# The int8 weights' preparation moved from the last attention to the expert choice

## The chip, the cores and the metric

The kernel runs on one core of one Trainium2 chip. The metric is device time in microseconds (us) for one execution of the whole program. Within the core five instruction streams run side by side: TensorE (PE, with its weight loads as PEld), VectorE (DVE), ScalarE (ACT), GpSimd (POOL) and the queue of SyncE (SP) that issues DMAs. They wait for each other only through semaphores.

## The reference, cut to what matters

Eight layers run one after the other on x of 2 x 1024 tokens by 256. The change touches the last three: the expert choice (`L2_ffn`), a cross attention onto 2 x 77 context rows (`L3_xattn`) and an int8 feed forward (`L3_ffn`).

```python
# expert choice: each of 8 experts takes its 1024 best of the 2048 tokens
top_scores, sel = jax.lax.top_k(scores.T, CAPACITY)
routed = xt[token_idx] * top_scores.reshape(-1, 1)
h = silu(einsum('ecd,edh->ech', routed, w1)) * einsum('ecd,edh->ech', routed, w3)
out = zeros_like(xt).at[token_idx].add(einsum('ech,ehd->ecd', h, w2).reshape(-1, dim))

# int8 feed forward: weights are scaled by row, rounded and clipped
def _weight_fake_quant(w):
    scale = jnp.max(jnp.abs(w), axis=1, keepdims=True) / QMAX          # QMAX = 127
    return jnp.clip(_ste_round(w / scale), -QMAX - 1.0, QMAX) * scale
xq = _act_fake_quant(x, clip_x[0])
gate = einsum('bsh,ih->bsi', xq, _weight_fake_quant(w_gate))           # w_gate, w_up: 704 x 256
up = einsum('bsh,ih->bsi', xq, _weight_fake_quant(w_up))
h = _act_fake_quant(jax.nn.silu(gate) * up, clip_down[0])
return einsum('bsi,hi->bsh', h, _weight_fake_quant(w_down))            # w_down: 256 x 704
```

The weights do not depend on x, so their preparation can be done at any time before the feed forward.

## The kernel before, in words

`program` runs the layers as a list of stages, each with its own `Block`; between two blocks all engines meet. Every engine's order is written out by hand, so an engine that waits holds up all that stands behind it in its own list.

`choice_experts` (names `ch_`) works through 16 groups s of 512 tokens, two for each of the 8 experts. In a group PE does the first layer (`layer1`, four column blocks c, into PSUM pairs that it shares with the group's other blocks: block c = 2 may start only when DVE has taken block 0 with `ch_hid`, L2682), turns the next group's rows (`turn`, L2511) and does the second layer of the group before (`layer2`). DVE in group s does, in this order: at the start of an even group the one-hot table of a coming expert (`one_hot`, L2614) and the table of row numbers (`table`, L2619 to L2626); for each block the product `ch_hid` (L2682) and its low part (L2648); then the low part of the turned rows (L2638), `routed(s + 2)` (L2633, which waits until the rows of group s + 2 have been gathered), the low parts of the next expert's weights (L2643, two in an even group and one in an odd one), and the two output copies of group s - 1 (`take_output`, L2656). POOL issues four indirect DMAs that add a group's outputs (`add`, L2477, each pair after its output copy), and then four that gather a later group's rows (`gather`, L2467). SP loads the experts' weights, one expert ahead.

`narrow_attention` (names `L_` for both of its calls; the first and the last attention are the same code) runs over 16 tiles n of 128 tokens. Per tile PE turns the probabilities (L3319), computes the scores of tile n + 3 (L3310), turns the output of tile n - 1 (L3340, after DVE's addition into x, L3549), attends (L3330) and projects (L3347); scores are computed up to n = 12. DVE takes the scores with the mask (L3526, which frees the PSUM of the scores), finds the maxima (L3534), divides (L3539, L3543) and adds into x (L3549). POOL subtracts the maxima (L3472) and adds the bias (L3474). ACT does the exponentials and the copies out of PSUM.

`DownWeights` prepares the int8 weights in pieces. `load` issues five DMAs; `clear` is a memset on POOL; `step`, on DVE, has 14 pieces: steps 0 to 3 the row maxima of gate and up (L2763), 4 their scales (L2774, L2776), 5 and 6 the row maxima of down (L2768), 7 its scales, and a copy of them spread over 128 columns (`d_wide`, L2798), 8 to 11 the clips of gate and up (L2781, L2783), 12 and 13 those of down; `round`, on ACT, has 14 pieces (L2817, L2821). In the kernel before all of these sit in the last attention, which got the object as `a.down`: DVE does step n - 1 at the end of tile n (n = 1 to 14), ACT two roundings per tile for n = 5 to 11. `int8_feed_forward` (names `q_`) then turns the int8 weights on PE and reads `d_wide` there (L2948).

Of the kernel before, what the change touches and what calls it, by code (L numbers as in the profile page):

```python
# [18 lines left out]
P = 128  # L19
D = 256  # L20
KC = D // P
# [657 lines left out]
class Attention:  # L679


    def __init__(self, tag, wq, wk, wv, wo, bo, bq, bk, bv, mask, mask_is_bool, beside=None, constants=(), down=None):
# [3 lines left out]
        self.scale, self.constants, self.down = 16 ** -0.5, constants, down  # L686
# [1701 lines left out]
def choice_experts(nc, k, i):  # L2388
    with ExitStack() as ctx:
# [36 lines left out]
        y = sb("y", [P, 2, G, D])  # L2426

# [22 lines left out]
        @block.sync  # L2450
        def _(sp):
            for e in range(1, E):
                load_weights(sp, e)
            for n in range(2):
                sp.wait_ge(added[n], 16 * G * (GROUPS // 2))

        @block.gpsimd
        def _(pool):
# [11 lines left out]
            def add(s):  # L2470
                for half in range(2):
# [4 lines left out]
                    for u in (2 * half, 2 * half + 1):  # L2476
# [4 lines left out]
                           ).then_inc(lanes_ready, 1)  # L2481
            pool.wait_ge(choice_stored, 32)
# [79 lines left out]
        def _(act):  # L2562
# [27 lines left out]
            for s in range(GROUPS):  # L2590
                for c in range(CHC):
                    q = s * CHC + c
                    act.wait_ge(gu_psum, q + 1)
                    if q >= 2:
                        act.wait_ge(hid_ready, q - 1)
                    nc.scalar.activation(silu[:, q % 2, :], ps_gu(q)[0], ACT.Silu).then_inc(silu_ready, 1)  # L2596
                    if c:
                        hid_round(q - 1)
                hid_round(s * CHC + CHC - 1)
                if s + 1 < GROUPS:  # L2600
                    rows_hi(s + 1)
                e = s // TURNS + 1
                if e < E:
                    for m in ((0, 1) if s % TURNS == 0 else (2,)):
                        weight_hi(e, m)

        @block.vector
        def _(dve):
# [62 lines left out]
            for s in range(GROUPS):  # L2671
# [22 lines left out]
                if s:  # L2694
                    for half in range(2):
                        take_output(s - 1, half)
            for half in range(2):
                take_output(GROUPS - 1, half)
# [17 lines left out]
class DownWeights:  # L2716
# [7 lines left out]
    def allocate(self, ctx):  # L2724
        nc = self.nc

        def sb(name, shape, dt=F32):
            return ctx.enter_context(nc.sbuf_tensor("qw_" + name, shape, dt))

        sem = Semaphores(nc, ctx, "qw_")  # L2730
        self.wq, self.wdq = sb("wq", [P, 2, IC, D], BF16), sb("wdq", [P, KC, IH], BF16)
        self.w_scale, self.w_inv = sb("w_scale", [P, 2, IC]), sb("w_inv", [P, 2, IC])
        self.d_scale, self.d_inv, self.d_wide = sb("d_scale", [P, KC]), sb("d_inv", [P, KC]), sb("d_wide", [P, KC, P])
# [51 lines left out]
    def step(self, dve, step):  # L2785
# [8 lines left out]
        elif step == 7:  # L2794
            self.scales(dve, self.d_scale[:], self.d_inv[:], 7)
            dve.wait_ge(self.chain_sem, 8)
            for kc in range(KC):
                self.nc.vector.tensor_copy(self.d_wide[:, kc, :], self.d_scale[:, kc:kc + 1].broadcast_to([P, P])  # L2798
                                           ).then_inc(self.ready, 1)
# [8 lines left out]
    def finished(self, dve):  # L2808
        dve.wait_ge(self.ready, KC + 4 + KC)
# [23 lines left out]
def int8_feed_forward(nc, k, i, out, down):  # L2833
    with ExitStack() as ctx:  # L2834
# [4 lines left out]
        wq, wdq, w_scale, d_scale, d_wide = down.wq, down.wdq, down.w_scale, down.d_scale, down.d_wide  # L2839
        d_row, clip = sb("d_row", [P, D]), sb("clip", [P, 2])  # L2840
# [14 lines left out]
        rest_loaded, ident_ready, cleared = sem("rest_loaded"), sem("ident_ready"), sem("cleared")  # L2855
# [63 lines left out]
        def _(pe):  # L2919
# [25 lines left out]
            for c in range(IC):  # L2945
                turn(WD_TURN + c)
            for kc in range(KC):
# [196 lines left out]
def narrow_attention(nc, k, a, source):  # L3144
# [3 lines left out]
    with ExitStack() as ctx:  # L3148
# [11 lines left out]
        first, down = a.beside is not None, a.down  # L3160
        if down:
            down.begin(ctx)
# [55 lines left out]
        def _(sp):  # L3218
# [22 lines left out]
            if down:  # L3241
                down.load(sp)
# [145 lines left out]
        def _(act):  # L3388
# [42 lines left out]
            for n in range(NT):  # L3431
# [22 lines left out]
        def _(pool):  # L3454
            nc.gpsimd.memset(vbd[:], 0.0).then_inc(cleared, 1)
            if down:
                down.clear(pool)
# [19 lines left out]
        def _(dve):  # L3477
# [79 lines left out]
            for n in range(NT):  # L3557
# [8 lines left out]
                if down and 1 <= n <= down.STEPS:  # L3566
                    down.step(dve, n - 1)
# [9 lines left out]
            else:  # L3577
                next_statistics(NT - 1)
                dve.wait_ge(next_ready, NT)
                down.finished(dve)  # L3580


def program(nc, i, out):
    k = Shared()
    with ExitStack() as ctx:
        def sb(name, shape, dt=F32):
# [33 lines left out]
            lambda: choice_experts(nc, k, i),  # L3620
            lambda: down.allocate(late),
            lambda: narrow_attention(nc, k, Attention(
                tag="L3_", wq=i["L3_xattn_Wq"], wk=i["L3_xattn_Wk"], wv=i["L3_xattn_Wv"], wo=i["L3_xattn_Wo"],
                bq=i["L3_xattn_bq"], bk=i["L3_xattn_bk"], bv=i["L3_xattn_bv"], bo=i["L3_xattn_bo"],
                mask=i["mask_Bx1xSxS2_fk0"], mask_is_bool=False, down=down), k.choice_total),
# [61 lines left out]
```

## Time and profile before

| | |
|---|---|
| median of 3 runs | 1756.26 us (1755.68 to 1774.14) |
| profiled execution, its own time | 1769.39 us |
| its span, first to last instruction | 1767.6 us |
| mean granted clock of TensorE | 0.903 |
| PE busy over the span | 1469.9 us (83%) |
| DVE busy over the span | 1119.2 us (63%) |
| POOL busy over the span | 643.7 us (36%) |

The groups of the expert choice run from about 1199 to 1498 us after the span's start, the last attention from about 1509 to 1674, the int8 feed forward from there to the end. Times below are counted from the span's start. A busy share is an average over stages with different limits, so a stage is read from its own rows. The granted clock is a share of full speed: 1.00 is 2.4 GHz and 0.50 is 1.2 GHz, and a value between them is a stretch that had some of both.

### The profile page before, as it was taken

The page shows a single profiled execution, that of the slowest core. Times are in us where ns is not written, and L with a number is a line of the kernel's source. Part 1 is how long each engine was busy: PE and PEld are TensorE (multiplying, and loading weights), DVE is VectorE, ACT ScalarE, POOL GpSimd, SP SyncE. Part 2 cuts the span into 40 slices and gives each one's busy share as a digit, 9 for nine tenths or more (in the row PEclk, how much of TensorE's full clock was granted, in tenths as well). Part 3 has the DMA queues.
Part 4 walks back from the last instruction along what each step waited for, and adds up shares of the span by engine and source line. Part 5 has one row for each costly group of instructions (what it writes and reads, how often), then busy time and mean ns, then how long its engine had stood idle before and what let it go on. Part 6 is the DMA issues. An engine that isn't in the chain of part 4 may idle for free. (4 is left out here: it accounts for less than half of the span.)

```text
span 1767.6 us, 25197 instructions
## 1 busy us (share of the span) xinstructions
PE 1469.9 (83%) x9418; PEld 1234.3 (70%) x9418; DVE 1119.2 (63%) x2427; ACT 747.1 (42%) x1295; POOL 643.7 (36%) x438
## 2 busy tenths in 40 slices
PE   6997769998868999994889987638999998598854
PEld 4786558886658999993667766417888887377622
DVE  5875677975446767772565553575666654568678
ACT  3543535442116767761435332103333332245365
POOL 0561225566013555542122222122665655144200
PEclk9997879999869999997799998778999999789778
DMA  5000000000345677754100000412444533500001
GB/s 180 1 1 5 1 1 1 1 1 1 110 149 183 211 222 227 214 152 101 38 1 1 1 1 0 133 45 63 102 99 96 109 75 42 144 1 1 1 1 48
DMA packets 94063, 122.01 MB, mean 69 GB/s; under 512 B 12188, under 2 KB 79159, under 8 KB 93943
## 3 DMA queue, kind: packets, MB, share of 16 engines
q1 hardware_dynamic: 72823, 91.56, 16.0%
q0 software_dynamic: 21120, 28.85, 9.0%
q8 instruction: 76, 1.25, 0.3%
q14 instruction: 44, 0.36, 0.1%
HBM read 94.95 MB, written 25.43 MB: 68 GB/s over the span
## 5 line engine op out<-in xcount | busy, mean ns | idle before, releaser
L1194 POOL DMA_INDIRECT t_total<-t_y,t_index x46 | 99.7, 2167 | 138.8 <-DVE t_y L1315 128.8
L2477 POOL DMA_INDIRECT ch_total<-ch_y,ch_index x64 | 103.7, 1621 | 123.2 <-DVE ch_y L2656 108.3
L3472 POOL TENSOR_TENSOR L_s<-L_s,L_mx 128x1232 f32<-128x1232 f32 x32 | 77.3, 2417 | 147.7 <-DVE L_mx L3534 147.7
L2596 ACT ACTIVATE ch_silu<-ch_ps 128x512 f32<-128x512 f32 x64 | 38.3, 599 | 177.3 <-PE ch_ps L738 177.3
L736 PE MATMUL t_ps<-t_hT_hi,t_w_hi 128*128 128x256 f32 x368 | 106.8, 290 | 7.6 <-DVE t_w_lo L1303 6.0
L736 PE MATMUL ch_ps<-ch_hT_hi,ch_w_hi 128*128 128x512 f32 x256 | 103.9, 406 | 7.4 <-DVE ch_hid L2682 4.1
L736 PE MATMUL t_ps<-t_w_hi,t_act_hi 128*128 128x256 f32 x368 | 105.8, 288 | 0.0
L738 PE MATMUL t_ps<-t_hT_hi,t_w_lo 128*128 128x256 f32 x368 | 105.6, 287 | 0.0
L737 PE MATMUL t_ps<-t_hT_lo,t_w_hi 128*128 128x256 f32 x368 | 105.6, 287 | 0.0
L737 PE MATMUL t_ps<-t_w_lo,t_act_hi 128*128 128x256 f32 x368 | 104.0, 283 | 0.0
L738 PE MATMUL t_ps<-t_w_hi,t_act_lo 128*128 128x256 f32 x368 | 104.0, 283 | 0.0
L737 PE MATMUL ch_ps<-ch_hT_lo,ch_w_hi 128*128 128x512 f32 x256 | 102.7, 401 | 0.0
L738 PE MATMUL ch_ps<-ch_hT_hi,ch_w_lo 128*128 128x512 f32 x256 | 102.5, 400 | 0.0
L2682 DVE TENSOR_TENSOR ch_hid<-ch_silu,ch_ps 128x512 f32<-128x512 f32 x64 | 43.6, 686 | 87.3 <-ACT ch_silu L2596 86.4
L3330 PEld LDWEIGHTS L_ps<-L_vb,L_pT 128*128 128x128 f32 (+1 forms) x640 | 78.8, 202 | 14.2 <-ACT L_pT L3439 14.2
L3330 PE MATMUL L_ps<-L_vb,L_pT 128*128 128x51 f32 (+2 forms) x640 | 82.1, 287 | 7.3 <-ACT L_pT L3439 7.2
L2467 POOL DMA_INDIRECT ch_hg<-ch_rows,ch_index x64 | 69.9, 1092 | 33.3 <-issue 18.9
L417 PE MATMUL L_ps<-wk_vw,L_pT 128*128 128x256 f32 (+1 forms) x320 | 74.0, 387 | 7.6 <-DVE x L626 5.3
L3526 DVE TENSOR_TENSOR L_s<-L_ps,L_neg 128x616 f32<-128x616 f32 x64 | 48.1, 794 | 48.5 <-PE L_ps L3310 48.5
L1327 DVE TENSOR_TENSOR t_act_lo<-t_whole,t_act_hi 128x512 fp32r<-128x512 f32 x92 | 61.6, 689 | 26.5 <-ACT t_whole L1289 23.7
L736 PEld LDWEIGHTS t_ps<-t_hT_hi,t_w_hi 128*128 128x128 f32 x368 | 72.2, 196 | 8.1 <-issue 6.2
L1184 POOL DMA_INDIRECT t_hg<-t_rows,t_index x46 | 49.5, 1076 | 72.7 <-issue 71.1
(524 smaller groups left out, 4467.1 us busy)
## 6 DMA issues: line engine op xcount, KB each, us to landing
t_w_in<-in_L_ffn_w1T SPq DMA_DIRECT2D x23, 1024.0 KB, 4.9
t_w_in<-in_L_ffn_w2T SPq DMA_DIRECT2D x23, 1024.0 KB, 5.7
ch_w_in<-in_L_ffn_w SPq DMA_DIRECT2D x24, 512.0 KB, 4.3
x<-in_x SPq DMA_DIRECT2D x4, 512.0 KB, 4.6
t_total<-x SPq DMA_DIRECT2D x1, 2048.0 KB
t_rows<-t2d_h SPq DMA_DIRECT2D x1, 2048.0 KB
x<-t_total SPq DMA_DIRECT2D x1, 2048.0 KB, 8.2
tb_w<-in_L_xattn_w SPq DMA_DIRECT2D x2, 1024.0 KB, 9.7
```

The source lines that it names most:

```text
L417: ins = nc.tensor.matmul(ps[:, 7, 0:D], pT[0:rows, n % 2, f, :], vw[0:rows, b, f, :], start=(f == 0), stop=(f == FC - 1))
L736: nc.tensor.matmul(out, sh, mh, start=start, stop=False)
L737: nc.tensor.matmul(out, sh, ml, start=False, stop=False)
L738: return nc.tensor.matmul(out, sl, mh, start=False, stop=stop)
L1184: nc.gpsimd.indirect_dma_start(out=hg[:, j % 3, u, :], out_offset=None, in_=rows, in_offset=bass.IndirectOffsetOnAxis(ap=index[:, 2 * j + ...
L1194: nc.gpsimd.indirect_dma_start(out=total, out_offset=bass.IndirectOffsetOnAxis(ap=index[:, 2 * j + u:2 * j + u + 1], axis=0), in_=y[:, j % ...
L1327: nc.vector.tensor_tensor(act_lo[:, j % 2, 2 * q:2 * q + 2, :], whole[:, q % 2], act_hi[:, j % 2, 2 * q:2 * q + 2, :].bitcast(F32), ALU.su ...
L2467: nc.gpsimd.indirect_dma_start(out=hg[:, s % 3, u, :], out_offset=None, in_=rows, in_offset=at(s, u)).then_inc(gathered[s % 3], 16)
L2477: nc.gpsimd.indirect_dma_start(out=total, out_offset=at(s, u), in_=y[:, s % 2, u, :], in_offset=None, compute_op=ALU.add).then_inc(added[s ...
L3330: ins = nc.tensor.matmul(ps_o()[:, h0 * HEAD:h1 * HEAD], pT[0:rows, n % 2, f, :], vb[0:rows, b, f, 0:(h1 - h0) * HEAD], start=(f == 0), st ...
L3472: nc.gpsimd.tensor_tensor(s[:, n % G], s[:, n % G], spread(mx[:, n % G, :], 2, [P, H, KEYS]), ALU.subtract).then_inc(shifted, 1)
L3526: nc.vector.tensor_tensor(s[:, n % G, c * 8:(c + 1) * 8, :].rearrange("p (j i) n -> p j i n", i=2), ps[:, 0:BANDS, c * 2 * KEYS:(c + 1) * ...
```

## The change

All of the weights' preparation moves into the expert choice. SP issues the five loads right behind those of expert 1 and ahead of those of expert 2; POOL clears its strip before the first gather; DVE does step s - 1 at the end of group s (s = 1 to 14), behind the two output copies; ACT does two roundings at the end of each of the groups 6 to 12. The wide copy of the down scales leaves DVE's step 7 and is made by POOL at the start of the int8 feed forward, with a wait of its own in front of its matmuls. The last attention keeps none of it.

```diff
-def choice_experts(nc, k, i):
+def choice_experts(nc, k, i, down):
         y = sb("y", [P, 2, G, D])
+        down.begin(ctx)
...
             for e in range(1, E):
                 load_weights(sp, e)
+                if e == 1:
+                    down.load(sp)
...
                            ).then_inc(lanes_ready, 1)
+            down.clear(pool)
             pool.wait_ge(choice_stored, 32)
...
                     for m in ((0, 1) if s % TURNS == 0 else (2,)):
                         weight_hi(e, m)
+                if 6 <= s < 13:
+                    down.round(act, 2 * (s - 6))
+                    down.round(act, 2 * (s - 6) + 1)
...
                         take_output(s - 1, half)
+                if 1 <= s <= down.STEPS:
+                    down.step(dve, s - 1)
+            down.finished(dve)
             for half in range(2):
                 take_output(GROUPS - 1, half)
...
         elif step == 7:
             self.scales(dve, self.d_scale[:], self.d_inv[:], 7)
-            dve.wait_ge(self.chain_sem, 8)
-            for kc in range(KC):
-                self.nc.vector.tensor_copy(self.d_wide[:, kc, :], self.d_scale[:, kc:kc + 1].broadcast_to([P, P])
-                                           ).then_inc(self.ready, 1)
...
             nc.gpsimd.tensor_copy(ident[:], k.ident[:]).then_inc(ident_ready, 1)
+            for kc in range(KC):
+                nc.gpsimd.tensor_copy(d_wide[:, kc, :], d_scale[:, kc:kc + 1].broadcast_to([P, P])).then_inc(wide_ready, 1)
...
+            pe.wait_ge(wide_ready, KC)
             for kc in range(KC):
                 ins = nc.tensor.matmul(ps_y[:, 0, kc * P:(kc + 1) * P], d_wide[:, kc, :], k.ident[:], start=True, stop=True)
...
-            if down:
-                down.load(sp)
...
-                if down and 5 <= n < 12:
-                    down.round(act, 2 * (n - 5))
-                    down.round(act, 2 * (n - 5) + 1)
...
-                if down and 1 <= n <= down.STEPS:
-                    down.step(dve, n - 1)
...
+            lambda: down.allocate(late),
+            lambda: choice_experts(nc, k, i, down),
-            lambda: choice_experts(nc, k, i),
-            lambda: down.allocate(late),
```

DVE in the last attention, kernel before, one tile with a clip: from the division of tile n - 1 to the same of tile n.

```order
1651 L3539 RECIPROCAL L_rden<-L_ps 128x16
1652 L3543 TENSOR_TENSOR L_o<-L_ps,L_rden 128x256
1653 L3549 TENSOR_TENSOR x<-x,L_ps 128x256
1654 L3526 TENSOR_TENSOR L_s<-L_ps,L_neg 128x616 x2
1655 L3534 TENSOR_REDUCE L_mx<-L_s 128x16
1656 L3553 BN_STATS st<-x 128x6
1657 L2781 TENSOR_SCALAR qw_w<-qw_w 128x768
1658 L2783 TENSOR_SCALAR qw_wq<-qw_w 128x768
1659 L3539 RECIPROCAL L_rden<-L_ps 128x16
```

In the changed kernel the two rows on `qw_w` are gone from every such tile, and the division follows the statistics at once:

```order
1654 L3534 TENSOR_REDUCE L_mx<-L_s 128x16
1655 L3553 BN_STATS st<-x 128x6
1656 L3539 RECIPROCAL L_rden<-L_ps 128x16
1657 L3543 TENSOR_TENSOR L_o<-L_ps,L_rden 128x256
1658 L3549 TENSOR_TENSOR x<-x,L_ps 128x256
```

DVE in the expert choice, kernel before, at the border from an odd group to an even one (`ch_lane` is the one-hot table, `ch_marks` to `ch_index` the table of row numbers):

```order
1402 L2633 TENSOR_TENSOR ch_hg<-ch_hg,ch_score 128x1024
1403 L2643 TENSOR_TENSOR ch_w_lo<-ch_w_in,ch_w_hi 128x1024
1404 L2656 COPY ch_y<-ch_ps 128x512 x2
1405 L2614 TENSOR_TENSOR ch_lane<-ch_lanes,ch_lo 128x2048
1406 L2619 COPY ch_marks<-ch_ps 128x40
```

The changed kernel at a border of the same kind, where a clip falls; its lines from 2471 on are a few higher, so L2640 is the L2633 of before and L2621 its L2614:

```order
1490 L2640 TENSOR_TENSOR ch_hg<-ch_hg,ch_score 128x1024
1491 L2650 TENSOR_TENSOR ch_w_lo<-ch_w_in,ch_w_hi 128x1024
1492 L2663 COPY ch_y<-ch_ps 128x512 x2
1493 L2791 TENSOR_SCALAR qw_w<-qw_w 128x768
1494 L2793 TENSOR_SCALAR qw_wq<-qw_w 128x768
1495 L2621 TENSOR_TENSOR ch_lane<-ch_lanes,ch_lo 128x2048
1496 L2626 COPY ch_marks<-ch_ps 128x40
```

The step stands between the output copies, which POOL's additions wait for, and the one-hot table, which has the first `ch_hid` of the group behind it.

## Rows read from the trace of the kernel before

**Rows 1.** Windows of the last attention: length, busy by engine, granted clock, DMA.

```profile
1589.10:1594.90 5.80, 5.56 (x53) 4.84 (x54) 5.04 (x8) 2.85 (x5) 2.93 (x3) 1.00 0.00 0
...
1601.40:1611.20 9.80, 8.96 (x53) 7.77 (x54) 5.21 (x9) 4.77 (x10) 2.93 (x2) 0.65 0.00 2
...
1639.20:1646.80 7.60, 5.48 (x52) 4.77 (x52) 7.50 (x10) 4.70 (x8) 3.25 (x2) 1.00 0.00 0
```

**Rows 2.** Timeline of DVE, last attention: start, length, instruction, idle before and releaser.

```profile
1589.13 1.50 DVE L3526 TENSOR_TENSOR L_s<-L_ps,L_neg 128x616 f32<-128x616 f32 x2 [0.69 <-PE L_ps L3310]
...
1634.88 2.49 DVE L2781 TENSOR_SCALAR qw_w<-qw_w 128x768 f32<-128x768 f32 x1
1637.41 0.96 DVE L2783 TENSOR_SCALAR qw_wq<-qw_w 128x768 bf16<-128x768 f32 x1
```

**Rows 3.** Timeline of PE, last attention: the output turns, one to a tile.

```profile
1577.66 0.38 PE L3340 MATMUL L_ps<-ident,L_o 128*128 128x128 f32 x2
...
1602.00 0.44 PE L3319 MATMUL L_ps<-ident,L_s 128*128 128x128 f32 x2 [1.32 <-ACT L_pT L3435]
...
1631.89 0.41 PE L3340 MATMUL L_ps<-ident,L_o 128*128 128x128 f32 x2 [2.09 <-DVE x L3549]
...
1654.67 0.59 PE L3340 MATMUL L_ps<-ident,L_o 128*128 128x128 f32 x2
...
1670.86 0.66 PE L3340 MATMUL L_ps<-ident,L_o 128*128 128x128 f32 x2 [0.60 <-DVE x L3549]
```

**Rows 4.** The same turns in the first attention.

```profile
63.15 0.38 PE L3340 MATMUL L_ps<-ident,L_o 128*128 128x128 f32 x2
...
129.53 0.38 PE L3340 MATMUL L_ps<-ident,L_o 128*128 128x128 f32 x2
...
148.54 0.66 PE L3340 MATMUL L_ps<-ident,L_o 128*128 128x128 f32 x2 [0.60 <-DVE x L3549]
```

**Rows 5.** One window of the first attention, a tile long.

```profile
92.20:99.60 7.40, 7.16 (x54) 5.97 (x53) 5.02 (x8) 2.95 (x5) 4.78 (x4) 0.77 0.01 2
```

**Rows 6.** By tile: count, ns min/median/max, first and last start.

```profile
L2763 DVE TENSOR_REDUCE qw_w_scale<-qw_w x4: 936/936/944, 1570.6 to 1592.4; 128x3 f32<-128x768 f32 x4
L2781 DVE TENSOR_SCALAR qw_w<-qw_w x4: 2491/2494/2497, 1627.3 to 1650.0; 128x768 f32<-128x768 f32 x4
...
L2781 DVE TENSOR_SCALAR qw_wd<-qw_wd x2: 507/508/509, 1654.9 to 1659.5; 128x704 f32<-128x704 f32 x2
...
L3472 POOL TENSOR_TENSOR L_s<-L_s,L_mx x16: 2247/2252/2255, 1553.6 to 1649.9; 128x1232 f32<-128x1232 f32 x16
```

**Rows 7.** Timeline of DVE, expert choice, from the end of group 3 on.

```profile
1271.80 1.23 DVE L2633 TENSOR_TENSOR ch_hg<-ch_hg,ch_score 128x1024 f32<-128x1024 f32 x1 [1.70 <-DMA ch_hg<-ch_rows,ch_index]
...
1275.27 2.28 DVE L2614 TENSOR_TENSOR ch_lane<-ch_lanes,ch_lo 128x2048 bf16<-128x2048 f32 x1
...
1278.06 0.43 DVE L2626 TENSOR_SCALAR ch_index<-ch_number 128x8 int32<-128x8 f32 x1
...
1289.94 1.23 DVE L2633 TENSOR_TENSOR ch_hg<-ch_hg,ch_score 128x1024 f32<-128x1024 f32 x1 [0.45 <-DMA ch_hg<-ch_rows,ch_index]
```

**Rows 8.** Waits from 1200 to 1505: who for whom, us, times, longest.

```profile
ACT ch_silu L2596 <- PE ch_ps L738: 177.3, 64, 6.4
...
PE ch_ps L736 <- DVE ch_hid L2682: 4.1, 4, 1.5
```

**Rows 9.** Timeline of POOL, expert choice: two of group 4's additions.

```profile
1276.96 2.05 POOL L2477 DMA_INDIRECT ch_total<-ch_y,ch_index  x1 [0.30 <-issue]
1279.31 1.56 POOL L2477 DMA_INDIRECT ch_total<-ch_y,ch_index  x1 [0.30 <-issue]
```

**Rows 10.** Windows at the start of the groups (share of DMA, GB/s last).

```profile
1194.00:1196.00 2.00, 1.56 (x8) 1.56 (x8) 0.39 (x1) 0.00 (x0) 0.00 (x0) 0.50 0.46 149
```

**Rows 11.** Timelines of POOL and PE at the start of the int8 feed forward.

```profile
1676.18 0.29 POOL L2911 CAST q_ident<-ident 128x128 bf16<-128x128 f32 x1 [23.07 <-POOLq L729]
...
1686.49 1.23 PE L2948 MATMUL q_ps_y<-ident,qw_d_wide 128*128 128x128 f32 x4
```

More of the change, by code:

```diff
@@ L679, with __init__ @@
 class Attention:
-    def __init__(self, tag, wq, wk, wv, wo, bo, bq, bk, bv, mask, mask_is_bool, beside=None, constants=(), down=None):
+    def __init__(self, tag, wq, wk, wv, wo, bo, bq, bk, bv, mask, mask_is_bool, beside=None, constants=()):
         self.tag, self.wq, self.wk, self.wv, self.wo, self.bo = tag, wq, wk, wv, wo, bo
@@ L685, in __init__ @@
         self.mask, self.mask_is_bool, self.beside = mask, mask_is_bool, beside
-        self.scale, self.constants, self.down = 16 ** -0.5, constants, down
+        self.scale, self.constants = 16 ** -0.5, constants
 class Chain:
@@ L2732, in allocate @@
         self.w_scale, self.w_inv = sb("w_scale", [P, 2, IC]), sb("w_inv", [P, 2, IC])
-        self.d_scale, self.d_inv, self.d_wide = sb("d_scale", [P, KC]), sb("d_inv", [P, KC]), sb("d_wide", [P, KC, P])
+        self.d_scale, self.d_inv = sb("d_scale", [P, KC]), sb("d_inv", [P, KC])
         self.loaded, self.down_loaded, self.cleared = sem("loaded"), sem("down_loaded"), sem("cleared")
@@ L2808, in finished @@
     def finished(self, dve):
-        dve.wait_ge(self.ready, KC + 4 + KC)
+        dve.wait_ge(self.ready, 4 + KC)
     def round(self, act, n):
@@ L2838, in int8_feed_forward @@
         sem = Semaphores(nc, ctx, "q8_")
-        wq, wdq, w_scale, d_scale, d_wide = down.wq, down.wdq, down.w_scale, down.d_scale, down.d_wide
-        d_row, clip = sb("d_row", [P, D]), sb("clip", [P, 2])
+        wq, wdq, w_scale, d_scale = down.wq, down.wdq, down.w_scale, down.d_scale
+        d_wide, d_row, clip = sb("d_wide", [P, KC, P]), sb("d_row", [P, D]), sb("clip", [P, 2])
         wgT, wuT = sb("wgT", [P, KC, IC * P], BF16), sb("wuT", [P, KC, IC * P], BF16)
@@ L2853, in int8_feed_forward @@
         ps_y = ctx.enter_context(nc.psum_tensor("q8_ps_y", [P, 2, BANK], F32))
-        rest_loaded, ident_ready, cleared = sem("rest_loaded"), sem("ident_ready"), sem("cleared")
+        rest_loaded, ident_ready, wide_ready, cleared = sem("rest_loaded"), sem("ident_ready"), sem("wide_ready"), sem("cleared")
         sigmoid_ready, moments_ready, act_rows, dve_rows = sem("sigmoid"), sem("moments"), sem("act_rows"), sem("dve_rows")
@@ L3159, in narrow_attention @@
         kbd, vbd = sb("kbd", [P, B, HK]), sb("vbd", [P, B, HC16, span])
-        first, down = a.beside is not None, a.down
-        if down:
-            down.begin(ctx)
+        first = a.beside is not None
         filler = sb("filler", [P, BANK], BF16)
@@ L3240, in _ @@
                 sp.dma_start(neg[:], a.mask.rearrange("(t p) n -> p t n", p=P)).then_inc(o_loaded, 16)
-            if down:
-                down.load(sp)
             if a.beside:
@@ L3455, in _ @@
             nc.gpsimd.memset(vbd[:], 0.0).then_inc(cleared, 1)
-            if down:
-                down.clear(pool)
             nc.gpsimd.memset(filler[:], 1.0).then_inc(filler_ready, 1)
@@ L3579, in _ @@
                 dve.wait_ge(next_ready, NT)
-                down.finished(dve)
 def program(nc, i, out):
@@ L3624, in program @@
                 bq=i["L3_xattn_bq"], bk=i["L3_xattn_bk"], bv=i["L3_xattn_bv"], bo=i["L3_xattn_bo"],
-                mask=i["mask_Bx1xSxS2_fk0"], mask_is_bool=False, down=down), k.choice_total),
+                mask=i["mask_Bx1xSxS2_fk0"], mask_is_bool=False), k.choice_total),
             lambda: int8_feed_forward(nc, k, i, out, down),
```

## The prediction
> **What bounds the kernel now.** I read the last attention first, by windows one tile long, because that is where work is taken away. A tile with only a maximum of the weights on DVE takes 5.80 us: PE is busy for 5.56 of it at full clock, DVE for 5.04 [rows 1]. There DVE waits for PE (0.69 us for the scores [rows 2]), so PE sets the pace and DVE's step is hidden. A tile with a clip takes 7.60 us; DVE is busy for 7.50 of it and PE for 5.48, at full clock too [rows 1]. There DVE sets the pace: PE waits 2.09 us for DVE's addition into x before it may turn the output [rows 3]. The third kind takes 9.80 us at a mean granted clock of 0.65 [rows 1]. PE fell to the 1.2 GHz level in it, shortly after an idle time of 1.32 us that ended at 1602.00 [rows 3]; DVE's step 4 stood just ahead of that.
>
> Then the timeline of PE: the output turns give the length of each tile. From the turn at 1577.66 to that at 1654.67 there are eleven tiles, n = 2 to 12, in 77.01 us, all with a step on DVE; the last tiles, without scores, go on to the turn at 1670.86 in 16.19 us [rows 3].
>
> The first attention is the same code with short steps of another kind. Its eleven tiles between the same two turns take 129.53 - 63.15 = 66.38 us [rows 4]. One of them took 7.40 us at a mean clock of 0.77, though PE was busy for 7.16 of it and DVE for only 5.02 [rows 5]. So some loss to the clock comes even without heavy steps.
>
> Last, the expert choice, by the waits and the timeline of DVE. PE waits there for DVE's `ch_hid` only four times, 4.1 us in all, at most 1.5 [rows 8]. These are the starts of even groups. At the border DVE waits 1.70 us for the gathered rows, scales them, does a weight part and the output copies, and then stands 2.28 us in the one-hot table before it comes to `ch_hid` [rows 7]. The gathered rows come from a ring: an output copy lets POOL add, POOL's gathers follow its additions, the rows land, DVE takes them and makes the next copy. At the end of the next, even group DVE waits for this ring again, 0.45 us [rows 7].
>
> **What the change removes.** All steps leave tiles n = 1 to 14. What the eleven tiles take without them is bounded from both sides. With every tile at PE's pace and full clock they take 10 x 5.80 + 5.45 = 63.5 us (5.45 is my estimate for tile 12, which ends without scores; 16.19 / 3 [rows 3] gives about that): 13.5 us saved. With the clock losses of the first attention they take 66.38: 10.6 saved. I take 10.6, since it is a measured run of the same code. The tail of 16.19 us [rows 3] is PE's already, and its steps of 0.51 us [rows 6] change nothing there. But it depends on the clock: the first attention needs 148.54 - 129.53 = 19.01 us for it [rows 4]. I take no change, with +2.8 us as the bound. ACT's roundings, POOL's memset and the five loads leave too; none of them had PE or DVE waiting at these tiles, so I count nothing.
>
> **What the change adds in the expert choice.** Each piece by its price:
>
> Steps 0 to 3 cost 0.94 us each [rows 6]. Steps 5 and 6 are the same operation on 704 elements a row, so at most as long. A clip of 768 elements without POOL in its way I put at 1.1 us: 0.51 x 768 / 704 = 0.55 for the first instruction [rows 6], and the same for the second. In the last attention the pair took 2.49 + 0.96 = 3.45 us [rows 2]; that is the other bound, and there POOL was in a subtraction of 2.25 us [rows 6]. In the choice POOL is in an indirect DMA instead. The small `ch_index` operation on DVE took 0.43 us at 1278.06, inside the POOL instruction that ran from 1276.96 to 1279.01 [rows 7, 9]: it did not wait for that one's end. So I take 1.1. The scale steps I put at 0.5.
>
> A step at the end of an even group is followed by an odd one, which begins without the one-hot table (2.28 us [rows 7]) and so has room for it. A step at the end of an odd group s lies straight in front of PE's wait in group s + 1. Of the delay that it gives, 0.45 us is taken back at the end of that group, where DVE would have waited for the gather [rows 7]; the rest is handed on. So: step 0 (group 2, where PE had no wait and I estimate 0.5 us of room) leaves 0.1; step 2: 0.1 + 0.9 = 1.0, leaves 0.5; step 4: 1.0, leaves 0.6; step 6: 1.4, leaves 1.0; step 8: 2.1. From group 12 on there is no one-hot table and PE doesn't wait, so steps 10 to 13 are covered and the 2.1 us stay. If all of it were covered, the cost would be 0; if the clips cost 3.45, steps 8 to 13 no longer fit the room either, and I get about 9 us.
>
> ACT's 14 roundings stand at the end of a group, ahead of its wait for PE; ACT waits for PE 177.3 us in 64 times there, up to 6.4 [rows 8], and two roundings are about a us (estimate from the clips' width). No cost. The loads, 2.1 MB on SP's queue, follow expert 1's weights and precede expert 2's, which DVE's low parts of expert 1 hold back until group 0 ends. They fall where DMA is at a share of 0.46 and dropping [rows 10]; first needed at the end of group 1. The first gathers are out by then. No cost; if a gather were pushed back by a load, at most a us or two, once.
>
> **The int8 start.** POOL's two copies stand behind the cast of the identity, 0.29 us for 128x128 [rows 11], so they end near 1677.3 and PE reads them at 1686.49 [rows 11]. Nine us of cover; nothing.
>
> **Sum.** 10.6 saved, 2.1 added: 8.5 us less. Against the profiled execution's own 1769.39 us that is 1760.9. The median of the runs is 1756.26, 13 us lower than the profiled one; I set the same 8.5 us against it: about 1748.
>
> **A rule that speaks against the change.** The additions of POOL took 2.05 us while the one-hot table ran on DVE and 1.56 after it [rows 7, 9], so DVE does slow POOL here, by 0.5 us for 2.28 of its own. The Trainium skill's page SBUF — State Buffer, section "SBUF: two separate sides", says that DVE in a mode that uses both its SBUF ports locks GpSimd out for the whole instruction, and that a DMA from POOL's queue then stalls since its descriptors can't be written. By that rule each clip would hold the ring for its full 1.1 us. By the rate of the row it is 0.5 x 1.1 / 2.28 = 0.24 us a clip, inside the 0.45 of play, and the sum stays.
>
> **Rivals.**
> - *Clips hold the ring.* Mechanism: POOL writes no descriptors while a clip runs, so additions, gathers and the next copies come later. For it: POOL's subtraction and the clip did exclude each other (2.49 against 0.51 us [rows 6]). Against: `ch_index` above. Steps 8 to 10 fall where the ring is tight: 3 x 1.1 = 3.3 us more, 5.4 in the choice; 1751.
> - *Clips wait out POOL's instructions*, at 3.45 us each as in the last attention: 9 us in the choice, 1.6 saved; 1755.
> - *The clock falls anyway.* PE at 5.56 of 5.80 us busy still loses time as it did once there [rows 5], in three tiles as dear as the 9.80 one, so 12 us dearer than 63.5: 75.5. Saves 1.5, pays 2.1; 1757. Against it: the first attention had one such tile in eleven.
> - *The tail falls into the pattern of the first attention*: 2.8 us; 1751.
> - *Slower.* Every step, not only a clip, keeps POOL from its DMAs for its full length. The ring has 0.45 us of play in two groups, so steps 0 to 11 lengthen it by their sum: 4 x 0.94 + 2 x 0.87 + 2 x 0.5 + 4 x 1.1 = 10.9 us, with 2.1 on top 13.0. That beats 10.6 by 2.4: 1759. It decides from 10.6 us in the choice on. Against it: 2.28 us of one-hot cost POOL only 0.5.
>
> **Chances.** The forecast (1743 to 1752) has 0.55, the clips on the ring 0.13, the clips at 3.45 us 0.08, the clock 0.10, the tail 0.07, slower 0.07. The lower end is both best bounds, 13.5 saved and 0 to 1 paid, about 1743, less 2 for what the runs' own spread allows: 1741. The upper end takes in the slower case and 2 of spread: 1761. A measurement of this kernel tells about 1% from no change, 17.6 us. No case reaches that: faster by more 0.03, slower by more 0.03, within 0.94.
>
> **What would show each step.** Right: no tile of 7.6 us in the last attention, its tiles n = 2 to 12 in 64 to 69 us, DVE waiting for PE's scores in nearly all. In the expert choice PE's waits for `ch_hid` up from 4.1 us by two or three, in groups 4 to 10; clips of 0.5 to 0.6 us an instruction; the choice 1 to 4 us longer from first product to last output copy. Wrong: a clip's first instruction over 1.5 us in the choice; POOL's additions near 2.6 us behind a clip; DVE's waits for gathered rows up in every group; last attention tiles near 10 us at a clock of 0.65 without a wait of PE before them; a longer wait of PE for the first gathered rows.

## The result, and the profile after

The changed kernel takes 1751.85 us (median of 18 runs), the kernel before 1759.4 us in the 18 runs beside it: a ratio of 0.9959, 95% interval 0.994 to 0.9978, or 7.2 us less (3.9 to 10.6). Forecast were 1748 us and 8.5 us less. The change is below the 1% that the prediction took as the least a single measurement can tell; it takes the 18 runs of each kernel to see it.

The page of the changed kernel, its first part:

```profile
PE 1452.5 (83%) x9418; PEld 1218.9 (70%) x9418; DVE 1107.1 (63%) x2425; ACT 746.5 (43%) x1295; POOL 647.7 (37%) x440
```

The two profiled executions must not be subtracted from one another as a whole. Their spans are 1767.6 and 1745.6 us, 22 us apart, but 11.1 us of that had been gained before the expert choice's first `ch_hid` (1205.4 us before, 1194.3 after), nearly all of it in stages that the change doesn't touch. So stages are compared. Windows of the kernel after: the stretch of the choice from its first to its last `ch_hid`, one stretch in it, the eleven attention tiles between two output turns, and one of these tiles.

```profile
1194.30:1480.60 286.30, 276.37 (x1649) 238.12 (x1648) 185.58 (x260) 111.32 (x176) 150.72 (x110) 0.99 0.42 84
1307.70:1315.00 7.30, 7.25 (x24) 5.69 (x25) 2.58 (x4) 1.73 (x3) 5.98 (x5) 0.77 0.60 90
1565.35:1630.05 64.70, 62.02 (x558) 53.89 (x557) 47.48 (x78) 31.14 (x55) 32.34 (x23) 0.97 0.01 2
1588.57:1594.37 5.80, 5.56 (x55) 4.83 (x53) 4.29 (x8) 2.85 (x5) 2.93 (x3) 1.00 0.00 0
```

The same two long stretches of the kernel before:

```profile
1205.40:1486.70 281.30, 273.87 (x1649) 236.62 (x1648) 173.86 (x238) 104.92 (x162) 147.28 (x110) 0.99 0.42 86
1577.66:1654.67 77.01, 68.12 (x558) 58.84 (x557) 68.64 (x97) 38.07 (x69) 33.51 (x22) 0.89 0.00 1
```

The eleven tiles went from 77.01 to 64.70 us, 12.3 less; DVE's busy time in them fell by 21.2 us, PE's by 6.1 for the same 558 instructions, so by the clock (0.89 to 0.97). The choice's stretch went from 281.3 to 286.3, 5.0 more. 12.3 - 5.0 = 7.3, which is what was measured, but in part by luck, since these two stretches are not all that changed. From the first `ch_hid` to the end of the span the kernel before takes 562.2 us and the changed one 551.3, 10.9 less. Of the difference 3.85 us lie in the tile just ahead of the eleven, which had a step before: 9.65 us before (1577.66 - 1568.01), 5.80 after (1565.35 - 1559.55). The turns that begin it:

```profile
1568.01 0.63 PE L3340 MATMUL L_ps<-ident,L_o 128*128 128x128 f32 x2
```

```profile
1559.55 0.38 PE L3345 MATMUL L_ps<-ident,L_o 128*128 128x128 f32 x2
```

What is left (2.3 us less ahead of that turn, 0.4 more in the last tiles, 2.2 more behind them) nearly cancels. So the forecast of 8.5 us is close, but both of its terms were too small, and their errors offset each other in part.

The output turns of PE after, from the first of the eleven tiles on, which answer to [rows 3]:

```profile
1565.35 0.38 PE L3345 MATMUL L_ps<-ident,L_o 128*128 128x128 f32 x2
1571.15 0.38 PE L3345 MATMUL L_ps<-ident,L_o 128*128 128x128 f32 x2
...
1630.05 0.38 PE L3345 MATMUL L_ps<-ident,L_o 128*128 128x128 f32 x2
...
1646.64 0.66 PE L3345 MATMUL L_ps<-ident,L_o 128*128 128x128 f32 x2 [0.60 <-DVE x L3549]
```

Ten of the eleven tiles take 5.80 us; the last, which ends without scores, takes 6.66 at a mean clock of 0.74, where e1_even has 5.43. The tail, the tiles behind the eleven, of 1646.64 - 1630.05 = 16.59 us is that of before (16.19). Now the choice. The waits there (the kernel before: [rows 8]):

```profile
PE ch_ps L736 <- DVE ch_hid L2689: 6.6, 4, 1.9
```

DVE from the border of groups 3 and 4 on (before: [rows 7]): output copies, step 2, the one-hot table, the first `ch_hid` of group 4, and the taking of the gathered rows at the end of that group.

```profile
1263.52 1.28 DVE L2663 COPY ch_y<-ch_ps 128x512 f32<-128x512 f32 x2
1264.72 0.94 DVE L2773 TENSOR_REDUCE qw_w_scale<-qw_w 128x3 f32<-128x768 f32 x1
1265.58 2.28 DVE L2621 TENSOR_TENSOR ch_lane<-ch_lanes,ch_lo 128x2048 bf16<-128x2048 f32 x1
...
1269.01 1.28 DVE L2689 TENSOR_TENSOR ch_hid<-ch_silu,ch_ps 128x512 f32<-128x512 f32 x2 [0.21 <-DVE ch_index L2633]
...
1280.11 1.22 DVE L2640 TENSOR_TENSOR ch_hg<-ch_hg,ch_score 128x1024 f32<-128x1024 f32 x1 [0.32 <-DMA ch_hg<-ch_rows,ch_index]
```

POOL's additions at the same border (before: [rows 9]):

```profile
1264.48 1.62 POOL L2480 DMA_INDIRECT ch_total<-ch_y,ch_index  x1 [4.99 <-DVE ch_y L2663]
1266.41 2.90 POOL L2480 DMA_INDIRECT ch_total<-ch_y,ch_index  x1 [0.30 <-issue]
1269.62 1.56 POOL L2480 DMA_INDIRECT ch_total<-ch_y,ch_index  x1 [0.30 <-issue]
```

The reduction itself does nothing to POOL: the addition at 1264.48 lies under it and takes 1.62 us, as without it. But it pushes the table 0.9 us later, and the next addition, which before began 1.69 us into the table (1276.96 - 1275.27), now begins 0.83 us into it. In both kernels that addition ends 1.45 us behind the table: 1266.41 + 2.90 - (1265.58 + 2.28) = 1.45, and before 1276.96 + 2.05 - (1275.27 + 2.28) = 1.46. An undisturbed one takes 1.56, so it gets almost nothing done while the table runs; below it is called held. So the gathered rows come later as well: from the first addition to the taking of the rows it is 1280.11 - 1264.48 = 15.63 us, before 14.90 (1289.94 [rows 7], less the addition's start at 1275.04). DVE, late itself, still finds a wait of 0.32 us. The prediction had let that wait absorb 0.45 us of each step.

At an even border no table follows. DVE and POOL at the end of group 10, where the step is a clip from 1399.89 on:

```profile
1399.89 0.55 DVE L2791 TENSOR_SCALAR qw_w<-qw_w 128x768 f32<-128x768 f32 x1
```

```profile
1399.66 1.62 POOL L2480 DMA_INDIRECT ch_total<-ch_y,ch_index  x1 [6.13 <-DVE ch_y L2663]
1401.58 1.58 POOL L2480 DMA_INDIRECT ch_total<-ch_y,ch_index  x1 [0.30 <-issue]
```

The clip begins 0.23 us after the first addition, which takes the 1.62 us that it takes without a clip.

### The profile page after: what moved, and what is told of

Its sections match the earlier page's. It is cut to its first block and busy times, and to the rows that moved or that the text cites. A ratio compares the mean times of both kernels' runs of the same rounds, so it can differ in the third digit from the quotient of the medians.

```text
span 1745.6 us, 25196 instructions
## 1 busy us (share of the span) xinstructions
PE 1452.5 (83%) x9418; PEld 1218.9 (70%) x9418; DVE 1107.1 (63%) x2425; ACT 746.5 (43%) x1295; POOL 647.7 (37%) x440
## 5 line engine op out<-in xcount | busy, mean ns | idle before, releaser
L2480 POOL DMA_INDIRECT ch_total<-ch_y,ch_index x64 | 107.9, 1686 | 124.8 <-DVE ch_y L2663 109.8
L3335 PEld LDWEIGHTS L_ps<-L_vb,L_pT 128*128 128x128 f32 (+1 forms) x640 | 74.3, 192 | 15.9 <-ACT L_pT L3444 15.9
L3335 PE MATMUL L_ps<-L_vb,L_pT 128*128 128x51 f32 (+2 forms) x640 | 77.9, 278 | 8.2 <-ACT L_pT L3444 8.2
```

The lines of the kernel that those rows point to most:

```text
L2480: nc.gpsimd.indirect_dma_start(out=total, out_offset=at(s, u), in_=y[:, s % 2, u, :], in_offset=None, compute_op=ALU.add).then_inc(added[s ...
L3335: ins = nc.tensor.matmul(ps_o()[:, h0 * HEAD:h1 * HEAD], pT[0:rows, n % 2, f, :], vb[0:rows, b, f, 0:(h1 - h0) * HEAD], start=(f == 0), st ...
```

## The experiments

Numbers of all kernels; "rows" is the time from the first addition behind an odd group to the taking of the rows at the end of the even group, at the five borders ahead of groups 2, 4, 6, 8 and 10, each worked out from two rows as above. The tail is the time from the end of the eleven tiles to the last output turn. All but the first two lines compare with a median of 1761.36 us of the kernel before (runs up to e3_table) or 1760.4 (the others). The ratios come from the runs and are not the quotients of these medians.

| kernel | median us | ratio (95%) | choice stretch | rows at the five borders | eleven tiles | tail |
|---|---|---|---|---|---|---|
| before | 1759.4 | 1 | 281.3 | 15.19, 14.90, 14.84, 14.85, 14.82 | 77.01 | 16.19 |
| after | 1751.85 | 0.9959 (0.994 to 0.9978) | 286.3 | 15.75, 15.63, 16.20, 15.67, 15.96 | 64.70 | 16.59 |
| r_after | 1751.45 | 0.9934 (0.9899 to 0.9969) | 286.5 | 15.63, 15.74, 16.19, 15.68, 16.05 | 65.09 | 15.45 |
| e1_even | 1749.67 | 0.9917 (0.9885 to 0.995) | 282.2 | 14.99, 14.83, 14.84, 14.85, 14.85 | 65.15 | 16.51 |
| e2_gap | 1746.81 | 0.9895 (0.9858 to 0.9932) | 282.2 | 14.87, 14.88, 14.89, 14.96, 14.86 | 65.14 | 15.46 |
| e3_table | 1754.63 | 0.995 (0.992 to 0.998) | 284.7 | 15.15, 15.65, 15.03, 15.62, 15.82 | 63.47 | 19.29 |
| r_before2 | 1767.63, one run | none | 280.9 | 15.00, 14.91, 14.85, 14.83, 14.83 | 80.96 | 16.64 |
| e5_early | 1749.44 | 0.9937 (0.9909 to 0.9965) | 281.7 | 14.99, 14.92, 14.84, 14.90, 14.88 | 67.55 | 15.91 |
| e6_odd | 1760.4 | 1.0 (0.9972 to 1.0029) | 291.5 | 16.08, 16.08, 16.99, 16.05, 18.14 | 65.15 | 17.01 |

**r_after: the changed kernel again.**

> The changed kernel once more, unaltered, beside the others on the same chip. Two lengths are read from its trace: the products' stretch (first to last start of ch_hid in the expert choice, 281.3 us in the kernel before and 286.3 in the changed one) and the eleven tiles of the last attention (output turns of n = 2 to n = 13, 77.0 and 64.7 us). If the changed kernel's two lengths belong to the change, they come out at 283.5 to 287 and 63.5 to 67 again, and the time at 0.992 to 0.999 of the kernel before. If they were luck of the clock in one execution, they come out nearer to 281 and 77.

The stretch (286.5), the five intervals and the eleven tiles came again within 0.4 us, so they belong to the kernel. Its ratio of 0.9934 and the first one's 0.9959 overlap in their intervals.

**e1_even: the steps in pairs, behind even groups only.**

```diff
-                if 1 <= s <= down.STEPS:
+                if s and s % 2 == 0:
+                    down.step(dve, s - 2)
                     down.step(dve, s - 1)
-                if 6 <= s < 13:
-                    down.round(act, 2 * (s - 6))
-                    down.round(act, 2 * (s - 6) + 1)
+                if 7 <= s < 14:
+                    down.round(act, 2 * (s - 7))
+                    down.round(act, 2 * (s - 7) + 1)
```

> The steps are done in pairs behind even groups only (s = 2, 4, .. 14), so that none stands between the output copies and the one-hot table; ACT's roundings start a group later. Theory A, the border: a step there pushes the one-hot table into POOL's second addition and ch_hid back, and that is the 5 us; then POOL's longest addition falls from 3.2 us to 2.1, the products' stretch from 286 to 281 to 283, and the time is 3 to 5 us below the changed kernel's. Theory B, the work itself: DVE's 12 us cost the choice the same wherever they stand; then the stretch stays at 285 to 287. Theory C, too much at once: two steps of 0.94 us don't fit the room at the start of an odd group, and PE waits there instead; stretch 284 to 287, with PE's waits for ch_hid in odd groups.

The same 14 steps with the same DVE time (185.56 against 185.58 us busy) cost 0.9 us instead of 5.0. Three profiles of the unchanged choice spread over 0.8 us (280.9, 281.3 and, in e5_early, 281.7), so 0.9 is hardly more than nothing. Windows of e1_even, and by tile the additions:

```profile
1197.30:1479.50 282.20, 275.06 (x1650) 237.07 (x1649) 185.56 (x261) 111.28 (x176) 147.15 (x110) 0.99 0.43 86
```

```profile
L2480 POOL DMA_INDIRECT ch_total<-ch_y,ch_index x64: 1553/1566/2048, 1229.6 to 1495.7; - x64
```

The longest addition is back at 2.05 us, and the five intervals are those of before. It is the place, not the work, that costs. The median is 1.8 us below r_after's, less than the 3 to 5 expected, but the intervals of the two ratios allow for it.

**e2_gap: the steps of odd groups put where DVE waits for the gathered rows.** Ahead of `routed(s + 2)`, at the end of an odd group, DVE stands 1.2 to 2.4 us idle anyway from group 3 on.

```diff
+                if s % 2 == 1 and s <= down.STEPS:
+                    down.step(dve, s - 1)
                 if s + 2 < GROUPS:
                     routed(s + 2)
...
-                if 1 <= s <= down.STEPS:
+                if s and s % 2 == 0 and s <= down.STEPS:
                     down.step(dve, s - 1)
```

> In odd groups the step stands ahead of routed, where DVE waits 1.6 us for gathered rows anyway; in even groups it stays behind the output copies. Theory A, the border: the steps in the odd groups lie inside that wait; POOL's longest addition falls to 2.1 us, the products' stretch to 281 to 283, the time 3 to 5 us below the changed kernel's. Theory B, the work itself: stretch 285 to 287 as in the changed kernel. Theory C, the ring: routed is what the ring hangs on, so anything put ahead of it lengthens the ring; stretch 285 to 288 and DVE's waits for gathered rows shorter by just the steps.

The stretch is 282.2 us here too; PE's idle time in it, 282.20 - 274.79 = 7.41 us, is that of before (281.30 - 273.87 = 7.43). With 1746.81 us it has the lowest median of the study: 14.6 us under the kernel before, 4.6 under the changed one beside it (r_after), of which the stretch explains 4.3. Its interval overlaps with those of r_after and e1_even, so the order of these three rests on the stretch and not on the medians.

```profile
1194.30:1476.50 282.20, 274.79 (x1650) 237.16 (x1649) 185.44 (x261) 111.33 (x177) 147.92 (x110) 0.99 0.43 86
```

**e3_table: the steps of odd groups behind the table instead of ahead of it.** They still stand ahead of `ch_hid`, so `ch_hid` is as late as in the changed kernel, but the table lies where it lay before.

```diff
                 if s % TURNS == 0 and 1 < e < E:
                     table(e)
+                if s and s % 2 == 0:
+                    down.step(dve, s - 2)
...
-                if 1 <= s <= down.STEPS:
+                if s and s % 2 == 0:
                     down.step(dve, s - 1)
```

> The steps that stood at the border from an odd group to an even one now stand behind the one-hot table and the row table of the even group, still ahead of its first ch_hid. So ch_hid comes as late as in the changed kernel, but the one-hot table runs where it ran in the kernel before. Theory A1, the one-hot table pushed into POOL's second addition lengthens the ring: POOL's second additions go back from 2.9 us to 2.05 and the products' stretch is 282.5 to 284.5, as the prediction's sum (2.1 us more than before) had it. Theory A2, only the delay of ch_hid counts and POOL's longer addition is harmless: stretch 285 to 287, unchanged.

The stretch is 284.7 us, 0.2 above the expected 282.5 to 284.5: 3.4 us of the 5.0 remain, 1.6 go. The second addition is back at 2.04 to 2.05 us at four of the borders, but at the borders of groups 4, 8 and 10 the interval stays long (15.65, 15.62, 15.82). POOL at the border of group 4 in e3_table:

```profile
1279.19 2.05 POOL L2480 DMA_INDIRECT ch_total<-ch_y,ch_index  x1 [0.30 <-issue]
...
1283.41 1.82 POOL L2480 DMA_INDIRECT ch_total<-ch_y,ch_index  x1 [0.30 <-issue]
...
1286.86 1.48 POOL L2470 DMA_INDIRECT ch_hg<-ch_rows,ch_index  x1 [0.30 <-issue]
```

DVE in the same stretch:

```profile
1283.10 0.69 DVE L2655 TENSOR_TENSOR ch_hid_lo<-ch_hid,ch_hid_hi 128x512 fp32r<-128x512 f32 x1
...
1286.80 0.68 DVE L2655 TENSOR_TENSOR ch_hid_lo<-ch_hid,ch_hid_hi 128x512 fp32r<-128x512 f32 x1
```

What the step pushes back now are the low parts `ch_hid_lo`, like the table an operation of two SBUF inputs, and they fall on POOL's fourth addition (1.82 us, 1.55 before) and second gather (1.48, 0.97 before). The first of them ends 1283.41 + 1.82 - (1283.10 + 0.69) = 1.44 us behind the DVE operation, the figure of the table. So at these three borders moving the step behind the table only changes what it pushes onto POOL. What goes lies at the other two: 0.60 us at group 2, and 1.17 at group 6. At group 6 the clock differs: after the wait for `ch_hid` the changed kernel runs 7.30 us at a mean clock of 0.77 (the window shown above), worth (1 - 0.77) x 7.30 = 1.7 us. PE had stood idle for 1.78 us just ahead of it, in r_after for 2.00, and the same window there shows 0.77 too. In e3_table it had stood 1.60 us and the window shows 1.00, as in the kernel before, with 1.45 us. So most of what e3_table gains is probably the clock's and not the table's; the two were not separated.

At group 10, where the step is a clip, the second addition still takes 2.33 us. POOL there:

```profile
1392.61 2.33 POOL L2480 DMA_INDIRECT ch_total<-ch_y,ch_index  x1 [0.30 <-issue]
1395.24 1.64 POOL L2480 DMA_INDIRECT ch_total<-ch_y,ch_index  x1 [0.30 <-issue]
```

DVE, the two instructions of the clip:

```profile
1394.29 0.56 DVE L2793 TENSOR_SCALAR qw_w<-qw_w 128x768 f32<-128x768 f32 x1
1394.89 0.56 DVE L2795 TENSOR_SCALAR qw_wq<-qw_w 128x768 bf16<-128x768 f32 x1
```

A clip that begins late in an addition lengthens it, here from 2.04 to 2.33 us, to an end 0.09 us behind the clip's first instruction. An addition that begins inside a clip is held as by the table: the one at 1395.24 ends 1395.24 + 1.64 - (1394.89 + 0.56) = 1.43 us behind the clip's second instruction. At group 12 both come again (1.87 us instead of 1.62, and 1.65 us). A reduction doesn't do this: at group 4 an addition began with 0.27 us of one to go and took its 1.56 us.

```profile
1281.55 1.56 POOL L2480 DMA_INDIRECT ch_total<-ch_y,ch_index  x1 [0.30 <-issue]
```

```profile
1280.87 0.95 DVE L2775 TENSOR_REDUCE qw_w_scale<-qw_w 128x3 f32<-128x768 f32 x1
```

In the changed kernel every clip begins 0.23 to 0.26 us after an addition has, and none of these additions is longer than the 1.56 to 1.62 us that it takes without one.

The tail of this one profile, 19.29 us, is the pattern of the first attention (19.01 [rows 4]), right behind eleven tiles at the best bound (63.47). The sum, 82.76 us, is 1.5 us above the 81.29 of the changed kernel. So that rival of the prediction does occur, in one profile of six with the steps moved.

**r_before2: the kernel before again.**

> The kernel before once more, for a second trace of it. If the 77.0 us of its eleven attention tiles and the 281.3 us of its stretch of expert products are the kernel's own, both come again: tiles with a clip at 7.5 to 7.7 us, the eleven tiles at 75 to 79 us, the stretch at 280.5 to 283 us, POOL's longest addition at 2.0 to 2.1 us. If they were that one execution's clock, the tiles without a fall of the clock come again and the sums differ by several us.

The stretch came again, 280.9 us. The eleven tiles came out at 80.96, above the expected 75 to 79. Windows of two of its tiles:

```profile
1597.00:1606.00 9.00, 8.76 (x54) 7.41 (x52) 4.56 (x8) 3.74 (x7) 2.93 (x2) 0.62 0.00 1
1626.39:1636.47 10.08, 10.08 (x52) 8.95 (x53) 7.66 (x10) 3.46 (x6) 3.24 (x2) 0.50 0.00 0
```

The first is the slow tile behind step 4, as in the other profile (its idle time of PE, 1.33 us there, was 1.32 [rows 3]). The second is new: a tile with a clip, entirely at the 1.2 GHz level, ahead of which PE had waited 2.09 us for x. So what the heavy steps cost the attention is partly a matter of the clock, and the tile in which the clock falls differs between executions: the tile ahead of the eleven, 9.65 us in the first profile, takes 5.81 here. Over all twelve tiles the two profiles agree, with 86.66 and 86.77 us. The six profiles without steps in the attention have 69.27 to 72.56 for these twelve, 71.1 on average, so taking the steps out gains 15.6 us and not 10.6.

**e5_early: the steps stay in the last attention, ahead of the scores.**

```diff
+                if down and 1 <= n <= down.STEPS:
+                    down.step(dve, n - 1)
                 if n + AHEAD < NT:
                     take(n + AHEAD)
                 if n >= 2 and not a.beside:
                     next_statistics(n - 2)
-                if down and 1 <= n <= down.STEPS:
-                    down.step(dve, n - 1)
```

> The kernel before, with each step of the weights kept in the last attention but put ahead of DVE's scores of the tile instead of behind its statistics. Behind the statistics a clip meets POOL's subtraction of 2.25 us and takes 2.49 us where the same instruction on 704 elements takes 0.51. Theory L (DVE's clip and POOL's subtraction exclude each other, and that wait, not the clip's own work, makes the 7.60 us tile): ahead of the scores POOL has only its addition of 0.72 us, so the first instruction of a clip takes 0.55 to 1.3 us, tiles with a clip 5.8 to 6.4 us, the eleven tiles 64 to 69 us, and the kernel is 8 to 12 us faster than before (ratio 0.993 to 0.9955) without moving a step to another stage. Rival P (any heavy DVE step sets the pace of these tiles, wherever it stands): tiles with a clip 7.3 us or more, the eleven tiles 75 to 79 us, ratio 0.999 to 1.001. Between 69 and 75 us: both have a part.

By its times theory L holds: 67.55 us for the eleven tiles, 0.9937, 11 us less than before without moving a step to another stage, as much as the change itself gains. The size was off: the first clip instruction takes 1.55 us, not 0.55 to 1.3, and tiles with a clip up to 6.99 us. DVE in e5_early, one clip:

```profile
1619.49 1.55 DVE L2781 TENSOR_SCALAR qw_w<-qw_w 128x768 f32<-128x768 f32 x1
1621.08 0.97 DVE L2783 TENSOR_SCALAR qw_wq<-qw_w 128x768 bf16<-128x768 f32 x1
```

POOL beside it:

```profile
1618.38 2.25 POOL L3472 TENSOR_TENSOR L_s<-L_s,L_mx 128x1232 f32<-128x1232 f32 x1 [3.38 <-DVE L_mx L3534]
1620.59 1.04 POOL L3474 TENSOR_TENSOR x<-x,L_bo_sb 128x256 f32<-128x256 f32 x1
```

The clip still meets the end of the subtraction, which is over at 1620.63; it ends 0.41 us later, so most of its own work, 0.55 us in the expert choice, comes behind it. The wait has shrunk, it is not gone. The scales of step 4 show the same: their first instruction, of only 12 columns, takes 2.11 us behind the statistics, 0.83 in e5_early and 0.16 in the expert choice. That instruction stands ahead of PE's idle time of 1.32 us and the 9.80 us tile of [rows 1, 3]. The Trainium skill's page SBUF — State Buffer, section "SBUF: two separate sides", describes an exclusive lock between a GpSimd operation and a VectorE operation in a mode that uses two ports, which goes to whichever starts first, for its whole instruction. If the clip is in such a mode, the rows on clip and subtraction agree.

**e6_odd: the mirror of e1_even, pairs behind odd groups only.**

```diff
-                if 1 <= s <= down.STEPS:
+                if s % 2 == 1 and s <= down.STEPS:
                     down.step(dve, s - 1)
+                    down.step(dve, s)
-                if 6 <= s < 13:
-                    down.round(act, 2 * (s - 6))
-                    down.round(act, 2 * (s - 6) + 1)
+                if 6 <= s < 11:
+                    for n in range(3 * (s - 6), min(3 * (s - 6) + 3, 14)):
+                        down.round(act, n)
```

> The changed kernel with the steps in pairs behind the odd groups (1, 3 to 13), none behind the even ones; ScalarE's roundings go three to a group. It is the mirror of the run with the pairs behind the even groups, which had 282.2 us for the stretch of expert products. Theory A (only what stands at an odd group's end costs: it lies straight ahead of the one-hot table and PE's wait, and the pushed table lies over POOL's second addition): the steps of groups 1 to 9 are 8.7 us instead of 4.35, so by the 5.0 us measured for those the stretch is 9 to 11 us longer than before, 290 to 292.5 us; PE's waits for ch_hid come to 9 us or more, POOL's longest addition to 3.2 to 3.9 us; the attention keeps its 64 to 66 us; ratio to before 0.996 to 1.0. Rival B (every step costs its part of the DVE time wherever it stands): the stretch is that of the changed kernel, 286 to 287 us, ratio 0.993 to 0.996.

Theory A in every number: a stretch of 291.5 us (290 to 292.5 expected), PE's waits for `ch_hid` 9.6 us, the longest addition 3.23 us, a ratio of 1.0. Between this kernel and e1_even lies nothing but the parity of the border, and the place of ScalarE's roundings: 291.5 - 282.2 = 9.3 us. Its border of group 4, POOL:

```profile
1275.19 1.58 POOL L2480 DMA_INDIRECT ch_total<-ch_y,ch_index  x1 [0.30 <-issue]
1277.08 1.87 POOL L2480 DMA_INDIRECT ch_total<-ch_y,ch_index  x1 [0.30 <-issue]
```

DVE there:

```profile
1275.22 2.29 DVE L2621 TENSOR_TENSOR ch_lane<-ch_lanes,ch_lo 128x2048 bf16<-128x2048 f32 x1
```

Two reductions push the table so far that the second addition begins 0.03 us ahead of it, and it isn't held (1.58 us); the third is, until 1.44 us behind the table. Here POOL is hardly delayed, and DVE's own lateness takes over: it finds the rows there (no wait at 1289.35), and the interval of 16.08 us is DVE's and PE's. At groups 6 and 10, the two longest intervals, the clock fell as well, after waits of PE of 2.30 and 3.15 us: the 7.30 us behind each of them show a mean of 0.77.

## Why the prediction was nearly right in its sum and wrong in a term

- **Attention, 10.6 us saved: right in mechanism, too small** (12.3 measured in the eleven tiles, 15.6 on average with the tile ahead of them). No tile of 7.6 us is left, the eleven take 64.70 us, inside the 64 to 69 named, and DVE waits for the scores. The step took the first attention, 66.38 us, as the likeliest; without steps it was 63.47 to 65.15 in six profiles, 64.8 on average. What the clock had added to the kernel before was underrated too: the eleven tiles left out the 9.65 us tile ahead of them, and the second profile of before has such a tile among the eleven.
- **Tail, no change: right** (16.59 against 16.19), with one profile in six in the other pattern.
- **Choice, 2.1 us added: wrong, 5.0.** The step that failed is "0.45 us is taken back at the end of that group, where DVE would have waited for the gather". That wait is not spare time, because the step delays the gather as well: it pushes an operation of two SBUF inputs onto POOL's additions. The wait stayed (0.45, 0.32, 0.41 and 0.36 us at four of five borders), and the five intervals grew by 0.56, 0.73, 1.36, 0.82 and 1.14 us, 4.6 of the 5.0. At four borders that is about the growth of the held addition (0.86, 0.85, 0.79 and 1.15 us); at the border of group 6, where the addition grew by only 0.28, the rest goes with the fall of the clock after PE's longer wait (1.7 us by its window). The prediction had no clock term in the choice.
- **Where the room is: half right.** Steps behind even groups are nearly free, as it said (e1_even), and the price is at the odd borders. PE's waits for `ch_hid` rose by 2.5 us, inside the two or three named; that sign was too weak, since it leaves out the clock.
- **Clips at 1.1 us: nearly right** (0.55 + 0.65; for the down part 0.52 + 0.62). That they hold the ring, as the rule that stood against the change has it, did not happen in the changed kernel, where each begins just behind the start of an addition. It is the timing that spared the ring and not the kind of instruction: e3_table has additions that clips did lengthen, by 0.08 to 0.29 us. The rate that the prediction used instead, 0.5 us of hold for 2.28 us of table, was a misreading of [rows 7, 9]: the hold was not a share of the table but nearly all of what was left of it when the addition began (0.49 us of 0.59). The longest addition, 3.19 us, does stand at a clip's border, by the table that the clip pushed. The Trainium skill's page SBUF — State Buffer, section "SBUF: two separate sides", also has the lock for an operation of VectorE with two SBUF inputs against a GpSimd one that reads SBUF. If an indirect DMA counts as such an operation, the 1.45 us behind the table agree, but the other order differs: in e6_odd the addition at 1275.19 began first and didn't block the table, which began 0.03 us later and took its 2.29 us.
- **Rivals.** "Clips hold the ring" gave 5.4 us in the choice, close to 5.0 by luck: in the changed kernel no clip held an addition, and steps of reductions cost as well (0.73 us at group 4). "Slower" asked for 10.6 us there, which e6_odd shows how to reach (10.2, ratio 1.0). "The clock falls anyway" didn't come in the attention of the changed kernel (0.97); the other profiles without steps there have at most two tiles of 7.4 to 7.5 us, not three of 9.8.
- **Loads, ScalarE's roundings, POOL's memset, the int8 copies at nothing:** nothing in the trace speaks against it; none was tried alone.

What stays open is the share of the clock against the hold within the 5.0 us, to better than a us: a longer wait of PE comes before the fall, so the two can't be taken apart fully here. Nor does the length of PE's wait alone decide: in the changed kernel 1.94 us of it, ahead of group 10, were followed by no fall, nor were 2.01 in r_after.

## What to carry to other kernels

A wait that a profile shows on an engine is spare time only if what it waits for doesn't move along; before inserting work, follow the awaited transfer back and ask which of its steps the insertion pushes. Put inserted work directly ahead of the wait, as e2_gap does, and not behind the work that the next stage waits for: the same 14 steps cost 0.9 or 10.2 us here. And before moving work out of a stage, try it at another place in the same stage: e5_early gained as much that way.

## What was not expected of the hardware

The one-hot table, a VectorE operation of two SBUF inputs, holds POOL's indirect DMAs that begin while it runs: an addition that starts inside it ends 1.43 to 1.46 us behind its end, wherever it started (2.05 us 1.69 us into the table, 2.90 at 0.83, 3.19 at 0.53), while one that started 0.03 us ahead went through in 1.58. No semaphore of the program makes it wait, so the engines wait for each other not through semaphores alone. A clip over an addition that began 0.23 us ahead of it leaves it at 1.62 us; a clip that begins late in an addition, or in which an addition begins, does lengthen it (2.33 for 2.04, 1.64 for 1.56). A reduction in which an addition began left it at 1.56.
